# Message layers: variance root ahead of the copies, sums set one group later, gathers signalling four semaphores in turn

## The edit

ScalarE takes the root of group i + 1 ahead of the copies of group i (and the first root ahead of the second relu), instead of behind them. VectorE sets the sums of group i - 3 while it normalises group i, instead of those of group i - 2. The gathers signal four semaphores in turn instead of two, and TensorE's loop over them takes four halves a turn instead of two.

```diff
--- before.py
+++ after.py
@@ -842,6 +842,7 @@
 
 
     IT = M_GNN // (2 * CH)
+    SIGNALS = 4
     with ExitStack() as c:
         sb = lambda n, s, d=F32: c.enter_context(nc.sbuf_tensor("g_" + n, s, d))
         sem = semaphores(nc, c, "g_")
@@ -876,7 +877,8 @@
          std_ready, sums_set, away_ready) = (sem(n) for n in (
              "dv", "table_rows", "mean_ready", "ctx_done", "bias_ready", "norm_ready", "turned", "turned_sb", "made",
              "relu_done", "relu_used", "var_ready", "std_ready", "sums_set", "away_ready"))
-        gathered, hot_ready, summed, added = (two(n) for n in ("gathered", "hot_ready", "summed", "added"))
+        hot_ready, summed, added = (two(n) for n in ("hot_ready", "summed", "added"))
+        gathered = [sem(f"gathered{q}") for q in range(SIGNALS)]
         nc.all_engine_barrier()
         block = c.enter_context(nc.Block())
         table_v = table.rearrange("(b p) d -> p b d", p=P)
@@ -918,7 +920,7 @@
                             n = i * (2 * CH) + k * CH + j
                             gp.indirect_dma_start(
                                 out=got[:, k, j, :], out_offset=None, in_=table,
-                                in_offset=bass.IndirectOffsetOnAxis(ap=t.gnn_idx[:, n:n + 1], axis=0)).then_inc(gathered[k], 16)
+                                in_offset=bass.IndirectOffsetOnAxis(ap=t.gnn_idx[:, n:n + 1], axis=0)).then_inc(gathered[(i * 2 + k) % SIGNALS], 16)
 
         @block.scalar
         def _(act):
@@ -981,14 +983,14 @@
 
             def to_next(l):
                 relu(l, 0)
+                root(l, 0)
                 relu(l, 1)
-                root(l, 0)
                 for i in range(NG):
+                    if i + 1 < NG:
+                        root(l, i + 1)
                     turn(l, i)
                     if i + 2 < NG:
                         relu(l, i + 2)
-                    if i + 1 < NG:
-                        root(l, i + 1)
                     if i > 0:
                         store(l, i - 1)
                 store(l, NG - 1)
@@ -1017,10 +1019,11 @@
                 pe.wait_ge(bias_ready, SET + l + 1)
                 if l > 0:
                     pe.wait_ge(table_rows, SET + l * NG)
-                with pe.Fori(0, IT) as i:
-                    for k in range(2):
+                with pe.Fori(0, IT * 2 // SIGNALS) as turns:
+                    for q in range(SIGNALS):
+                        i, k = turns * (SIGNALS // 2) + q // 2, q % 2
                         n = l * IT + i
-                        pe.wait_ge(gathered[k], (n + 1) * (16 * CH))
+                        pe.wait_ge(gathered[q], (l * (IT * 2 // SIGNALS) + turns + 1) * (16 * CH))
                         pe.wait_ge(hot_ready[k], SET + n + 1)
 
                         pe.wait_ge(added[k], SET + n)
@@ -1106,8 +1109,8 @@
                 g = l * NG + i
                 ve.wait_ge(relu_done, SET + g + 1)
                 group_statistics(v, ch, z[:, i % 2, :, :], s, var_ready)
-                if i > 1:
-                    start_sums(l, i - 2)
+                if i > 2:
+                    start_sums(l, i - 3)
                 group_inverse(ve, v, ch, s, std_ready, g)
                 for j in range(GRP):
                     zj = z[:, i % 2, j, :]
@@ -1141,6 +1144,7 @@
                 if l < LAYERS - 1:
                     for i in range(NG):
                         normalise(l, i)
+                    start_sums(l, NG - 3)
                     start_sums(l, NG - 2)
                     context(l + 1)
                     start_sums(l, NG - 1)
```

## The program it belongs to

```python
h = x @ W_in + b_in
for l in range(Wl.shape[0]):
    h_scaled = h * dinv
    msg = jax.ops.segment_sum(h_scaled[cols], rows, num_segments=n) * dinv
    global_ctx = jnp.mean(h, axis=0) @ Wg[l] + bg[l]
    z = jax.nn.relu((h + msg) @ Wl[l] + bl[l] + global_ctx)
    mu = jnp.mean(z, axis=-1, keepdims=True)
    var = jnp.var(z, axis=-1, keepdims=True)
    h = (z - mu) * jax.lax.rsqrt(var + EPS) * gamma[l] + beta[l]
```

## The kernel as it stood

| | before |
| --- | --- |
| median of 3 runs | 7139.82 us (7134.3 to 7140.47) |
| the profiled execution's own time | 7150.98 us |
| span of the profile | 7149.3 us |
| busy: PE, DVE, ACT, POOL | 3661.4, 2743.1, 1941.6, 4347.2 us |
| gathers of the message layers (L919) | 3328, 948 ns each |
| mean granted clock of TensorE | 0.731 |

### One profiled run, no edit

The page is one execution under the profiler, slowest core; times in us unless marked ns, Lnnn a source line. Parts: engine busy times, 40 slices in busy tenths (PEclk is TensorE's granted clock), DMA queues, the critical chain, the costliest instruction groups (busy, mean ns, idle before and its releaser), DMA issues. The chain is left out here.

```text
span 7149.3 us, 53661 instructions
## 1 busy us (share of the span) xinstructions
PE 3661.4 (51%) x11180; PEld 2744.7 (38%) x11180; DVE 2743.1 (38%) x6941; ACT 1941.6 (27%) x4583; POOL 4347.2 (61%) x4583
## 2 busy tenths in 40 slices
PE   0215555655555555545655545555552566666520
PEld 0113344444444444444444434444442444444320
DVE  7973333333433333333333333333335422222226
ACT  0002333333333333343333333333332211111100
POOL 0032577777177777617777753777773677777771
PEclk9557777677767777777777777777775688888755
DMA  0002333333133333313333322333332322222234
GB/s 10 0 34 80 96 102 103 103 103 102 53 108 103 102 103 103 98 62 104 103 103 102 103 77 81 102 103 104 103 102 66 101 40 47 39 47 40 47 100 141
DMA packets 331308, 594.42 MB, mean 83 GB/s; under 512 B 88092, under 2 KB 216516, under 8 KB 331064
## 3 DMA queue, kind: packets, MB, share of 16 engines
q0 software_dynamic: 198848, 456.28, 23.5%
q1 hardware_dynamic: 132344, 136.89, 5.7%
HBM read 512.22 MB, written 80.66 MB: 83 GB/s over the span
## 5 line engine op out<-in xcount | busy, mean ns | idle before, releaser
L919 POOL DMA_INDIRECT g_got<-gnn_table,gnn_idx x3328 | 3156.5, 948 | 1669.4 <-issue 1072.7
L1028 PE MATMUL g_ps<-g_got,g_hot 128*128 128x256 f32 x6656 | 2427.6, 544 | 1847.7 <-DMA g_got<-gnn_table,gnn_idx 1847.7
L1028 PEld LDWEIGHTS g_ps<-g_got,g_hot 128*128 128x128 f32 x6656 | 1854.3, 285 | 2421.3 <-issue 1108.4
L1091 DVE TENSOR_TENSOR region<-region,g_ps 128x256 f32 x3328 | 1399.8, 421 | 2749.1 <-PE g_ps L1028 2334.0
L928 ACT ACTIVATE g_away<-iota_f,gnn_node 128x128 f32<-128x128 f32 x3328 | 1017.2, 388 | 2764.6 <-PE g_ps L1028 2739.0
L1392 POOL DMA_INDIRECT x_got<-gat_table,gat_idx x1024 | 982.4, 959 | 312.2 <-issue 312.2
L1453 PE MATMUL x_ps<-region 128*128 128x448 f32 x896 | 413.8, 623 | 385.6 <-ACT region L1503 380.9
L934 ACT ACTIVATE g_hot<-g_away 128x1024 f32<-128x1024 f32 x416 | 439.5, 1057 | 13.1
L1453 PEld LDWEIGHTS x_ps<-region 128*128 128x128 f32 x896 | 195.8, 222 | 590.5 <-ACT region L1503 400.6
L1556 DVE TENSOR_TENSOR x_e<-x_got,x_adst 128x128 f32<-128x128 f32 x32 | 9.5, 298 | 958.1 <-DMA x_got<-gat_table,gat_idx 958.1
L1465 PE MATMUL x_ps<-region 128*128 128x256 f32 x1568 | 345.4, 381 | 24.1 <-DVE region L1586 24.1
(11 more groups left out here) (341 smaller groups left out, 2183.1 us busy)
## 6 DMA issues: line engine op xcount, KB each, us to landing
g_got<-gnn_table,gnn_idx POOLq DMA_INDIRECT x3328, 2.8
y<-region SPq DMA_DIRECT2D x28, 896.0 KB, 4.2
region<-y SPq DMA_DIRECT2D x28, 896.0 KB, 11.4
gnn_table<-region SPq DMA_DIRECT2D x21, 896.0 KB, 4.0
x_got<-gat_table,gat_idx POOLq DMA_INDIRECT x1024, 2.4
res<-x_run SPq DMA_DIRECT2D x32, 384.0 KB, 2.7
gnn_table<-in_rows SPq DMA_DIRECT2D x7, 896.0 KB, 4.1
a_xg<-in_x SPq DMA_DIRECT2D x7, 896.0 KB
```

The source lines that it names most:

```text
L919: gp.indirect_dma_start(out=got[:, k, j, :], out_offset=None, in_=table, in_offset=bass.IndirectOffsetOnAxis(ap=t.gnn_idx[:, n:n + 1], axi ...
L1028: last = nc.tensor.matmul(half(4 * k, j), hot[:, k, j, :], got[:, k, j, :], start=True, stop=True)
L1091: ins = v.tensor_tensor(m, m, half(4 * k, j), ALU.add)
```

## A guess before measuring

The prediction took gather issue to bound the sums stage and the store-to-store ring the layer changes. Five rounds, 7.75 us shorter each, give some 39 us a change, 116 us for three; signals nothing. Forecast 7020 us, range 6995 to 7060.

## Measured

The kernel now needs 2.8% less time.

| | before | after |
| --- | --- | --- |
| median | 7139.48 us (7134.3 to 7140.47, 4 runs) | 6941.75 us (6938.6 to 6941.95, 4 runs) |
| ratio, 95% interval | | 0.9723 (0.9707 to 0.974) |
| span of the profile | 7149.3 us | 6940.2 us |
| gathers wait for the table, three layer changes | 444.8 us | 309.7 us |
| idle of GpSimd between two gathers ("issue") | 1072.7 us | 1012.2 us |

The account below looks back on a forecast made before the run.

Parts of the forecast that it names:

- I count nothing for the signals: Sums stage: TensorE's four-half loop and two more semaphores touch an engine that waits for gathers; counted as nothing.
- the plain step between two issues: Sums stage, GpSimd: nearly all its idle time is the step between two issues, 1072.7 us over 3323.
- The strongest counter-case: Gather issues: longer signalling slows each of 3328 by over 0.04 us, costing about 130 us; about 7155 us; slower, 0.03.
- a round would fall from 17.08 to about 9.3 us: Layer change: VectorE no longer stands behind the store; five rounds save 7.75 us each, some 39 us a change.
- a few us more: Layer change, first groups: they may give a few us beyond the 116 us for three changes.
- The forecast of 9.33 us: Layer change, one group: TensorE's turn 3.12 plus multiply 6.21 us remain; the store of 2.67 fits beside the turn.
- the risk of delaying the copies: Layer change: the root now delays the copies; semaphores take some of the gain back, no size given.

## Looking back

### Why the prediction was wrong

The forecast was 7020 us (6995 to 7060), faster; the time is 6941.75 us. The direction and the larger part held, but the gain is 197.7 us and not 120.

**The main cause.** Of the 197.7 us, about 135 come from the layer change, where the gathers' wait for the new table fell from 444.8 to 309.7 us in three changes, and about 60 from GpSimd, which before stopped for some 2 us behind every 112 gathers and no longer does (its idle between gathers fell from 1072.7 to 1012.2 us). The runs separate the two: the new order without the new signals took 7004.66 us against 7140.63, 136 us less; the signals without the new order took 7075.69, 65 us less.

**The step that failed: "I count nothing for the signals".** The prediction called nearly all of GpSimd's idle the plain step between two issues, and saw in the four semaphores only waits of TensorE, which waits for gathers anyway. The row that it read carried the answer: 1072.7 us over 3323 steps, the longest 2.4 us. At 0.30 us a step, which is what the timeline shows between nearly all gathers, the steps make about 1000 us; the rest are 29 stops of about 2.35 us. They belong to the signalling: with two semaphores in the otherwise changed kernel they are back at the same gathers (idle 1071.0 us), and with four in the otherwise old kernel they are gone (1012.2 us). The strongest counter-case, gathers made slower by the longer pattern, had the effect at the right place with the wrong sign.

**What the stop waits for.** The stops come at a fixed count of gathers, whatever the layer. That something with room for 112 of them fills up is argued from this. The Trainium skill's page "DMA: Bandwidth & Descriptors" says, in "SWDGE vs HWDGE vs iDMA", that the descriptors of GpSimd's DMAs are written to rings in SBUF. By the section "The descriptor swizzle" of the same page of the Trainium skill, a transfer of 1 MiB to 128 partitions takes 9 descriptors on each engine for either direction, and by its "Terms" one has 16 bytes. The Trainium skill's page "SBUF — State Buffer", section "SBUF size: 192, 224, or 256?", puts the ring space at 16 KiB of a partition. If a gather of 128 rows takes as many descriptors, and one engine's ring for one direction fills the space of one partition, these figures give an estimate of 16384 / (9 x 16) = 113 gathers; the 112 of the trace are near it.

The trace shows what ends a stop. Just ahead of it, GpSimd issued two gathers within the 2.8 us that a gather takes to land: the last of one half, on one semaphore, and the first of the next half, on the other. In all 29 stops of the kernel before, the next gather starts 1.81 us after the first of these two has landed, and 0.48 to 0.68 us after the second has. The interval that stays fixed shows which landing GpSimd follows: that of the last gather of the other half, with which the other half's semaphore has its full count, and not that of the gather just ahead. What fills the 1.81 us was not seen. With four semaphores, used by halves in turn or two for each half, at least one had got its last gather ten gathers, or 12.5 us, before the place where the stops had been, and there is no stop, although as many gathers are under way; so it is no wait for all that is under way. All runs fit a rule by which, when the room runs out, GpSimd looks at the semaphore that was signalled longest ago and goes on when it has the full count of the gathers issued on it. They fit as well a rule by which any one semaphore with its full count will do. That it is one of these is argued from these cases; what GpSimd looks at was not seen. By either, the place matters: 112 is seven rounds of 16, so the room always runs out just behind a change of halves, where neither of two semaphores is quiet. Two semaphores with halves of another size were not run.

**The layer change: mechanism right, size short.** The prediction held that VectorE stood behind the store with the next group's subtraction, that a round would fall from 17.08 to about 9.3 us when the sums came a group later, and that this is worth 116 us in three changes. The round fell to 9.13 us, and 135.1 us came off the wait. The term that was mis-sized is the first round. The prediction gave the first groups "a few us more" and put nothing in the sum. There the second turn came 11.72 us after the first and now comes 6.57 after, and from the first turn to the first store it is 4.4 to 4.8 us less in each of three changes, 13.5 us in all. The five later rounds gave 39.9 us in the first change, and 120.0 in three, where 39 and 116 were forecast.

**What limits a round: named wrongly.** The forecast of 9.33 us was turn plus multiply on TensorE, 3.12 + 6.21, with the store beside the turn. Measured, it is store plus multiply, 2.67 + 6.28 us and short hand-overs, and the turn lies beside the store, because it takes 1.69 us instead of 3.12: TensorE no longer idles 7.9 us ahead of it, and its granted clock there is 1.00 instead of 0.54. The size came out right because the two things that lie side by side, a turn of 3.12 us in the forecast and a store of 2.67 us with its hand-overs in the run, are nearly as long; that is luck in part.

**The parts of the new order.** The prediction priced the two moves together: the sums set later were to free VectorE, and the root ahead of the copies was to be in time for it, at the risk of delaying the copies. With the sums alone the kernel took 7032.4 us, 108 us less than 7140.63; with the root alone 7126.22, 14 us less; with both, and two semaphores as before, 136 us less. Alone, the root leaves VectorE waiting 191.9 us for stores (194.6 before). The sums alone leave a ring of 10.2 to 10.7 us a round through turn, copies, relu, root and subtraction, with VectorE waiting 53.7 us for the root where it was 19.0; the root ahead of the copies opens that one.

### What to carry to other kernels

Read the longest value of a wait, not only its total: a mean step of 0.32 us hid 29 stops of 2.35 us at a fixed count, and such regular stops suggest a resource that fills up. Where GpSimd issues gathers without a break, give them enough completion semaphores that one of them always has all its gathers landed; two that alternate by halves of eight weren't enough here, four were, in either arrangement. When a wait in a ring of engines is moved, look for the ring that closes next: here one part alone gave 108 us, the other 14, and both 136.

### What the runs showed of the hardware that was not expected

- The choice of the semaphores that a gather signals changes when the next gather can be issued: 1072.7 us of idle between gathers with two, 1012.2 to 1012.5 with four.
- A stop between gathers ends a fixed time after a landing: 1.81 us behind the last gather of the other half, in all 29 stops, where the rule between two gathers is an idle step of 0.30 us.
- The same 14 transposes take 3.12 us at a granted clock of 0.54, after 7.91 us of idle, and 1.69 us at 1.00 straight behind a multiply: TensorE, taken out of its waits, here also ran faster.
